# Silu, residual adds, row sums and score maxima of a fused patch, scan and attention kernel moved between engines

**Trace summary.** How to read it: one execution, slowest core, us unless ns; L and a number is a source line. 1 busy time by engine, 2 the same in 40 slices (tenths; PEclk the granted TensorE clock), 3 DMA queues, 4 the chain that set the end, 5 groups by cost and what they waited for, 6 DMA issues and landing times.

```text
span 353.7 us, 4873 instructions; the slowest of 8 cores (347.2 to 353.7 us)
## 1 busy us (share of the span) xinstructions
PE 301.8 (85%) x1758; PEld 219.9 (62%) x1758; DVE 229.5 (65%) x411; ACT 172.4 (49%) x346; POOL 84.7 (24%) x71
## 2 busy tenths in 40 slices
PE   3796757655668969979978999899999999999997
PEld 2664423222436735545646777587879788979996
DVE  2545997999899989996366554566165033747652
ACT  1128727696424416514152252846962416586770
POOL 0160464654465454504020050200002002000000
PEclk9999699898998998995689999958999999999999
DMA  7914588962866974300000000002004200022231
GB/s 185 316 47 58 144 125 119 119 98 69 205 146 125 194 152 65 68 0 2 0 3 0 0 2 0 2 0 89 4 0 158 67 1 3 2 88 90 69 93 25
DMA packets 15652, 25.94 MB, mean 73 GB/s; under 512 B 1864, under 2 KB 12276, under 8 KB 15628
## 3 DMA queue, kind: packets, MB, share of 16 engines
q1 hardware_dynamic: 15416, 25.51, 33.1%
q10 hardware_dynamic: 212, 0.12, 0.1%
HBM read 25.12 MB, written 0.51 MB: 72 GB/s over the span
## 4 chain that ended last, share of the span: by engine, by line
PE 52%; DVE 23%; DMA 9%; issue 9%; POOL 4%; SPq 1%; ACT 1%; DVEq 0%; POOLq 0%; ACTq 0%
PE P L542 12%; DVE ring L1176 9%; DMA bc<-state_rows 7%; DVE P L1167 6%; PE P L609 5%; PE P L749 3%; PE P L547 3%; PE P L548 2%; DVE mf L1225 2%; PE P L772 2%; DMA pT<-in_patches 2%; PE P L773 2%; PE P L774 2%; POOL ring L1315 2%; PE P L750 2%
## 5 line engine op out<-in xcount | busy, mean ns | idle before, releaser
L1315 POOL TENSOR_TENSOR ring<-ring,bc 128x846 f32<-128x846 f32 x32 | 58.5, 1828 | 73.9 <-DVE P L1167 71.3
L609 PE MATMUL P<-ring,ident 128*128 128x462 f32 (+1 forms) x128 | 61.3, 611 | 16.4 <-POOL ring L1315 16.4
L1176 DVE TENSOR_TENSOR_SCAN ring<-abar,P 128x852 f32<-128x852 f32 x32 | 61.6, 1926 | 0.7
L782 ACT ACTIVATE abar<-dt,negA 128x282 f32<-128x282 f32 x96 | 43.0, 520 | 26.2 <-DVE ring L1176 26.1
L609 PEld LDWEIGHTS P<-ring,ident 128*128 128x128 f32 x128 | 25.4, 213 | 41.1 <-POOL ring L1315 26.6
L782 ACT ACTIVATE ge<-P,vec 128x282 f32<-128x282 f32 x48 | 23.6, 499 | 30.0 <-PE P L753 29.8
L1167 DVE TENSOR_TENSOR P<-zu,bc 128x846 f32<-128x846 f32 x32 | 33.6, 1048 | 4.2 <-DMA bc<-state_rows 2.2
L1290 POOL TENSOR_TENSOR sm<-sm,half 128x6 f32<-128x6 f32 (+1 forms) x8 | 10.9, 1368 | 85.8 <-DVE sm L984 40.3
L1279 DVE SCALAR_TENSOR_TENSOR h0n<-P,comb,h0n 128x192 f32<-128x192 f32 (+1 forms) x24 | 9.7, 410 | 26.7 <-PE P L542 13.5
L542 PE MATMUL P<-ew,ge 128*128 128x192 f32 (+1 forms) x144 | 25.7, 330 | 0.0
L542 PEld LDWEIGHTS P<-ew,ge 128*128 128x128 f32 (+1 forms) x144 | 20.2, 161 | 4.4 <-DVE h0n L1279 0.6
(11 more groups left out here) (191 smaller groups left out, 634.4 us busy)
## 6 DMA issues: line engine op xcount, KB each, us to landing
bc<-state_rows SPq DMA_DIRECT2D x32, 282.0 KB, 5.9
ew<-in_ew SPq DMA_DIRECT2D x6, 768.0 KB, 5.3
ew<-in_ew SPq DMA_DIRECT2D x6, 576.0 KB, 5.3
w_mw<-in_mw SPq DMA_DIRECT2D x1, 768.0 KB
pT<-in_cw SPq DMA_DIRECT2D x2, 288.0 KB, 4.1
w_mw<-in_mw SPq DMA_DIRECT2D x1, 576.0 KB
w_wgf<-in_wgf SPq DMA_DIRECT2D x1, 512.0 KB, 6.6
w_wup<-in_wup SPq DMA_DIRECT2D x1, 512.0 KB, 7.7
```

What stands on the lines that cost most here:

```text
L609: last = mm(P[:, bank + i, 0:MD * GB * (cols.stop - cols.start)], ident[:, :], h[:, :, cols], start=(k == 0), stop=(k == S - 1))
L782: return nc.scalar.activation(out_, in_, func, **kw)
L1176: T.tensor_tensor_scan(ring[:, j % NRING, :], abar[:, j % NABAR, :], bx_in_psum(), 0.0, ALU.mult, ALU.add).then_inc(s_h.sem, 1)
L1315: Q.tensor_tensor(v, v, b_or_c(j, 1), ALU.mult).then_inc(s_hc.sem, 1)
```

**Old kernel.**

| | before |
|---|---|
| three runs | 357.3 us median (356.33 to 386.99) |
| the profiled execution | 355.54 us |
| its span, slowest core | 353.7 us (the eight: 347.2 to 353.7) |
| PE busy | 301.8 us (85%) |
| DVE busy | 229.5 us (65%) |
| ACT busy | 172.4 us (49%), of it 14 table loads, 18.0 us |
| POOL busy | 84.7 us (24%) |
| chain that ended last | PE 52%, DVE 23%, DMA 9%, issue 9% |
| residual add on VectorE | 347 ns for one 128 x 192 tile |
| scaling after the RMS norms on VectorE | 584 ns for one 128 x 192 tile |

**Reference program.**

```python
h  = concat(conv16x16(x) + pos, txt)          # 64 + 77 = 141 tokens of 192
x0 = layernorm(h); hn = rmsnorm(x0, w1)
z  = (hn @ Win.T) * sigmoid(hn @ Wgate.T)     # 384 wide
y  = selective_scan(z) + D * z                # 16 states
x1 = x0 + y @ Wout.T
hf = rmsnorm(x1, wf)
h  = h + x1 + silu(hf @ Wg.T) * (hf @ Wup.T) @ Wdn.T
x3 = layernorm(h)                             # then the second layer:
q, k, v = split(layernorm(x3, g1, b1) @ Win.T + b)      # 12 heads of 16
x  = x3 + softmax(q @ k.T / 4) @ v @ Wo.T + bo
x  = x + gelu(x @ mw1 + mb1) @ mw2 + mb2
xm = layernorm(x, g2, b2)
out = h + x + sum_e comb_e * (gelu(xm @ W1_e + b1_e) @ W2_e + b2_e)   # 4 experts, top 2
```

**Change tried.** Silu is applied by ScalarE in one operation, where Tanh was, and VectorE is left with one product instead of two; the up weights are no longer halved. For group A alone, the residual of the output projection and of the down projection is added by TensorE, as one more product with the identity, and ScalarE copies the sum out; ScalarE also scales A's first RMS norm. The row sums are gathered on 32 partitions (12 heads, repeated), inverted there, and spread by a second product. The maxima are added by one more product per head inside the second scores; the `pl` unit and its addition on VectorE go. The two constant matrices for this are made on GpSimd. The lists of all four engines are in a new order.

```diff
 PE, old placement
-                elif kind == "pl":
-                    pe.wait_ge(e_mt.sem, e_mt.at(g, k + 1))
-                    for m in range(MH):
-                        last = mm(P[:, bank + m // 3, LE * (m % 3):LE * (m % 3) + LE], place[:, m, :], mT[:, :],
-                                  start=True, stop=True)
 PE, second scores
-                        last = mm(P[0:n, bank + a, LE * c:LE * c + LE], kr[r, m, sample, k0:k0 + n],
-                                  qr[r, m, sample, :], start=True, stop=True)
+                        dst = P[0:n, bank + a, LE * c:LE * c + LE]
+                        mm(dst, kr[r, m, sample, k0:k0 + n], qr[r, m, sample, :], start=True, stop=False)
+                        last = mm(dst, place[:, 2 * m + a, 0:n], mT[:, :], start=False, stop=True)
 PE, residuals (wout and down pass old=... for group A)
+                if old is not None:
+                    last = mm(P[0:rows, bank, 0:E], ident[0:rows, 0:rows], old[0:rows, t, :], start=False, stop=True)
 PE, row sums
-                    mm(P[:, bank, 0:MC * L], pick[:, :], cs[:, :, :].rearrange("p a l -> p (a l)"), start=True,
-                       stop=True).then_inc(s_sum.sem, 1)
+                    for slab in range(MC):
+                        last = mm(P[32:64, bank, 0:L], pick[:, slab, :], cs[:, slab, :], start=(slab == 0), stop=(slab == MC - 1))
+                    last.then_inc(s_sum.sem, 1)
+                elif kind == "sp":
+                    pe.wait_ge(s_rec.sem, s_rec.at(g, k + 1))
+                    for slab in range(MC):
+                        last = mm(P[:, bank, L * slab:L * slab + L], spread_out[:, slab, :], inverse[32:64, k, :],
+                                  start=True, stop=True)
 ACT
-                    A(gf[:, k, :], P[:, bank, 0:N], ACT.Tanh, scale=0.5).then_inc(s_tg.sem, 1)
+                    A(gf[:, k, :], P[:, bank, 0:N], ACT.Silu).then_inc(s_tg.sem, 1)
+                elif kind == "wout":
+                    A(xa[g][0:rows, k, :], P[0:rows, bank, 0:E], ACT.Copy).then_inc(e_wo.sem, 1)
+                elif kind == "dn":
+                    A(h0[g][0:rows, k, :], P[0:rows, bank, 0:E], ACT.Copy).then_inc(e_wd.sem, 1)
+                elif kind == "scale1":
+                    for t, (t0, rows) in enumerate(TILES):
+                        A(hn[g][0:rows, t, :], xa[g][0:rows, t, :], ACT.Copy, scale=sms[1][g][0:rows, 2, t:t + 1]
+                          ).then_inc(s_norm[1].sem, 1)
 DVE
-                    link(T.scalar_tensor_tensor(out=v, in0=v, scalar=1.0, in1=P[:, bank, 0:N], op0=ALU.add,
-                                                op1=ALU.mult))
                     T.tensor_tensor(v, v, P[:, bank + 1, 0:N], ALU.mult).then_inc(e_gu.sem, 1)
-                elif kind == "pl":
-                    T.tensor_tensor(v, v.bitcast(F32),
-                                    P[:, bank:bank + 2, 0:3 * LE].rearrange("p h (m l) -> p h m l", l=LE)[:, :, :, 0:L],
-                                    ALU.add).then_inc(e_nm.sem, 1)
+                elif kind == "rec12":
+                    T.reciprocal(inverse[32:64, k, :], P[32:64, PLACES["sum", g, k][0], 0:L]).then_inc(s_rec.sem, 1)
-                    link(T.reciprocal(inverse[:, :, :], P[:, bank, 0:MC * L].rearrange("p (a l) -> p a l", l=L)))
-                    T.tensor_tensor(v, halves_of(inverse), halves_of(cs), ALU.mult)
+                    T.tensor_tensor(v, halves_of(shares), halves_of(cs), ALU.mult)
```

More of the change, by code:

```diff
@@ L46 @@
 VW = 2 * HD
+HALF = 71
 MC = H * VW // 128
@@ L69 @@
            "wv": (2, E), "wo": (MC, E), "mw1": (2, HID), "mw2": (MM, E), "gw": (2, NEXP)}
-BEHIND = {3: ("attn", ["place", "split"]), 5: ("attn", ["wqk"]), 7: ("attn", ["wv", "pick", "mb2"]), 9: ("attn", ["wo"]),
+BEHIND = {3: ("attn", ["split"]), 5: ("attn", ["wqk"]), 7: ("attn", ["wv", "pick", "mb2"]), 9: ("attn", ["wo"]),
           S + 1: ("mlp", ["mw1"]), S + 3: ("mlp", ["mw2"]), S + 4: ("mlp", ["gw", "eb2", "earlier"])}
@@ L73 @@
          "ffn": ["wout", "wgf", "wup", "wdn"],
-         "attn": ["place", "split", "wqk", "wv", "wo", "pick", "mb2"],
+         "attn": ["split", "wqk", "wv", "wo", "pick", "mb2"],
          "mlp": ["mw1", "mw2", "gw", "eb2", "earlier"]}
@@ L107 @@
 BANKS = {"conv": 1, "tr": 2, "z": 2, "xp": 1, "dt": 1, "sum_s": 2, "wout": 1, "gu": 2, "dn": 1, "qp": 1, "qk": 1, "v": 1,
-         "S": 2, "mt": 1, "pl": 2, "S2": 2, "ctx": 1, "sum": 1, "ow": 1, "m1": 1, "m2": 1, "gate": 1, "cbt": 1, "b2": 1,
+         "S": 2, "mt": 1, "S2": 2, "ctx": 1, "sum": 1, "sp": 1, "ow": 1, "m1": 1, "m2": 1, "gate": 1, "cbt": 1, "b2": 1,
          "e1": 1, "eo": 1}
@@ L153 @@
     PE_: in_order(
[L154 to L158, removed]
@@ new lines @@
+        "A.conv B.conv A.tr A.z*3 B.tr A.xp A.dt*3 B.z*2 A.sum_s B.z A.sum_s B.xp B.dt*2 A.sum_s*4 B.dt "
+        "A.sum_s*10 A.wout*3 B.sum_s*2 A.tr B.sum_s A.gu*4 B.sum_s A.dn*3 B.sum_s*3 A.tr B.sum_s A.qp*2 A.qk*2 "
+        "A.qp B.sum_s A.qk*2 B.sum_s A.qk A.v A.qk*2 A.v A.qk*3 A.v A.qk*2 B.sum_s A.S*2 B.sum_s A.S*2 B.sum_s "
+        "A.v A.mt A.S2*2 A.S B.sum_s A.S A.S2*2 A.S B.sum_s A.S A.ctx A.mt B.sum_s A.S2 A.sum B.wout A.S2 B.wout "
+        "A.S2 B.wout A.S2 A.sp A.ctx A.sum B.tr A.sp B.gu*2 A.ow B.gu A.ow*2 B.gu A.tr B.dn A.m1*2 B.dn A.m1*4 "
@@ new lines @@
+        "B.dn A.m2*3 B.tr B.qp B.v B.qk*2 B.qp B.qk A.tr B.qk B.qp B.qk B.v A.gate B.qk*2 A.e1 B.qk A.e1 B.qk B.v "
+        "A.e1 B.v A.e1 B.qk*2 A.cbt A.e1 B.qk A.b2 A.e1 A.b2 A.e1 B.S A.e1 B.S A.e1 B.S A.e1 B.S A.e1 A.b2 B.S "
+        "A.eo B.mt B.S A.e1 B.S2 B.S A.eo B.S2*3 B.S A.eo B.mt B.ctx B.S2 B.sum A.e1 B.S2*2 A.e1 B.S2 A.e1 B.sp "
[3 rows of a table added]
+    ACT_: in_order(
+        "A.tr A.z*3 B.tr A.xp A.dt*2 A.dtend A.dec*3 B.z*2 A.dec B.z A.dec B.xp A.dec B.acc A.dec B.dt A.dec*2 "
+        "B.acc B.dt A.dec*2 B.acc A.dec B.dt B.dtend A.dec*4 B.dec*2 A.setup B.dec*2 A.wout*3 B.dec*2 A.scale1 "
+        "A.tr B.dec A.gu*4 B.dec A.dn B.dec A.dn*2 B.dec*2 A.tr B.dec A.qp*2 B.dec A.qk A.qp B.dec A.qk*4 A.v "
+        "A.qk*2 A.v A.qk*4 A.v A.qk B.dec A.mt A.v A.S2*2 B.dec A.S2*2 A.ctx A.mt A.S2*4 A.ctx B.tr B.gu*4 A.tr "
+        "A.m1 A.w1 A.m1*2 A.w1 A.m1*3 B.tr B.qp B.qk B.v B.qk*2 B.qp A.tr B.qk B.qp B.qk B.v B.qk*2 A.e1 B.qk "
+        "A.e1 B.qk A.gate A.e1 B.v A.e1 B.qk A.e1 B.qk*2 B.v A.e1*6 A.w1 B.mt A.e1 B.S2*4 B.mt A.w1 B.ctx B.S2*4 "
+        "A.e1*2 B.ctx A.e1*3 B.tr A.e1 B.m1*4 A.e1 B.m1*2 A.e1*5 B.tr B.w2 B.e1*3 B.gate B.e1*5 B.w2 B.e1*2 B.w1 "
+        "B.e1*6 B.w1 B.e1 B.w2 B.e1*5 B.w2 B.e1*2"),
@@ new lines @@
+    DVE_: in_order(
+        "A.conv A.norm A.scale B.conv B.norm A.z B.scale A.z*2 A.x1 B.x1 A.neg A.dt*2 A.dtend A.bx A.rec A.bx "
+        "A.rec B.z A.bx A.rec A.bx B.z A.rec B.z A.bx A.rec A.bx A.rec A.bx A.rec A.bx A.rec A.bx A.rec A.bx "
+        "A.rec A.bx A.rec A.bx A.rec B.dtend A.bx A.rec A.bx A.rec A.bx A.rec A.bx A.rec B.bx B.rec B.bx A.y "
+        "B.rec B.bx B.rec A.norm B.bx B.rec B.bx B.rec B.bx A.gu*2 B.rec B.bx A.gu*2 B.rec B.bx B.rec B.bx A.norm "
+        "B.rec A.scale B.bx B.rec B.bx A.qp B.rec A.qp B.bx A.qp B.rec B.bx B.rec B.bx B.rec A.S*4 B.bx B.rec "
+        "B.bx A.S*2 B.rec A.S*2 B.y A.rec12 B.wout*3 B.norm A.sum B.scale A.rec12 A.sum A.x3 B.gu*2 A.ow*2 B.gu "
+        "A.ow B.gu B.dn*2 A.w1*2 B.dn B.norm A.m2*2 B.scale A.m2 A.norm B.qp A.scale B.x3 B.qp A.xs B.qp A.gate "
+        "A.top A.cbt A.b2 B.S A.b2 B.S*4 A.b2 B.S A.w1 B.S*2 A.eo*2 B.rec12 B.sum A.eo B.rec12 B.sum A.eo A.w1 "
+        "B.ow*3 A.eo*2 B.m2*3 B.norm A.eo B.scale A.eo B.xs A.eo B.w2 A.eo B.gate B.gl*3 B.top A.eo*2 B.cbt "
+        "B.gl*2 B.b2*2 B.gl*3 B.b2 B.eo B.w2 B.gl B.eo B.gl B.w1 B.gl B.eo B.gl*3 B.eo*2 B.gl B.w1 B.eo B.gl*2 "
+        "B.w2 B.gl B.eo B.gl*4 B.w2 B.gl*2 B.eo*5"),
@@ L185 @@
     POOL_: in_order(
-        "A.norm B.norm A.acc A.hc*16 B.hc*2 A.norm A.h0w B.hc*6 A.norm B.hc*8 B.norm B.h0w B.norm A.x5 A.norm "
-        "A.h1x B.x5 B.norm B.h1x")}
+        "A.norm B.norm A.acc A.place A.hc*16 A.gather B.hc*2 A.norm B.hc A.h0w B.hc*5 A.norm B.hc*8 B.norm A.x5 "
+        "B.h0w B.norm A.norm A.h1x B.x5 B.norm B.h1x")}
 PLACES = place_banks()
@@ L210, in link @@
         self.eng.wait_ge(self.rises.sem, self.k)
-MEMSETS = 16
+MEMSETS = 17
 TOKEN_LOADS = GB * (len(BLOCKS) - 1)
@@ L248, in early_fusion_program @@
         half = sb("half", 128, 2, NT)
-        place = sb("place", 2 * H, MH, 128, dtype=F32R)
+        place = sb("place", 2 * H, H, HALF, dtype=F32R)
         split = sb("split", 128, 4, 128, dtype=F32R)
-        pick = sb("pick", 128, 128)
+        pick = sb("pick", 128, MC, 32)
+        spread_out = cut(W["wdt"][32:64, 0, :], 0, MC, 128)
         h0n, h0, xa, hn = (sbs(n, 128, NT, E) for n in ("h0n", "h0", "xa", "hn"))
@@ L267, in early_fusion_program @@
         cl = gf[:, 0:MD, :]
-        cs, inverse = (cut(gf[:, :, :].rearrange("p a n -> p (a n)"), MC * L * i, MC, L) for i in range(2))
```

(115 more changed lines are left out.)

20 lines of the change are left out of this document (removed), and 8 rows, old and new, of the table ORDER.

**Forecast.** VectorE was taken to bound the second group's scan and TensorE the stretch behind it. Terms -4 - 1.5 - 0.5 + 3 gave -3 us, perhaps 1 us more from the new order: 353.5 us, range 347.5 to 358.5 us.

**After the run.** Run time went up by 14.5%.

| | before | after |
|---|---|---|
| median | 358.26 us (356.33 to 386.99, four runs) | 409.81 us (407.87 to 412.41, four runs) |
| ratio to before | | 1.1445, 95% interval 1.1389 to 1.1501 |
| span of the slowest core | 353.7 us | 407.2 us |
| second scores, 16 units, each from its first product to the next instruction's start | 9.4 us (96 products) | 52.2 us (192 products) |
| last recurrence of the scan starts at | 162.1 us | 163.2 us |

What follows compares the result with a forecast made beforehand.

Steps and rivals of the forecast that it cites:

- The step that failed: Second scores: the dropped placement, 0.81 us a sample, is repaid by 24 small products of 0.058 us, 1.4 us.
- The sum: Whole kernel: -4 - 1.5 - 0.5 + 3, so -3 us, and perhaps 1 us more from the new order.
- The scan stage: Second group's scan, VectorE setting the pace: about 5 us of its work goes to ScalarE, 4 us of it counted.
- The division: Attention: the reciprocal of 128 x 423, 2805 ns, becomes one of a third of the length, near 0.95 us.
- the wait behind it: Attention: with a second multiplication of 0.71 us, the wait shrinks about 1 us; 1.5 us counted in the first group.
- The way to the other side: TensorE, at granted clock 0.83 from 140 to 170 us, does 7 us added work slowly: 361 us; no separate chance.

**Why the prediction was wrong.**

**The main cause.** The second scores became a strict alternation of 64-row products (scores) and 24-row products (which place the maxima). When the number of rows changes each time, TensorE starts its next product 0.21 us after the last, 0.32 us at the lower clock, where the score products alone had taken 0.058 us each. The sixteen units of second scores, of six heads each, grew from 9.4 to 52.2 us, on the engine that sets the end there. With the 24 rows padded by zeros to 64, and no product taken away, they took 11.1 us and the kernel 351.1 us instead of 409.8. With this part of the change alone, the kernel before took 411.0 us. With the old placement put back and the rest of the change kept, it took 361.9 us.

The Trainium skill, "TensorEngine Tiling (Array Packing)", section Key Properties, says that a change of the tiling mode, and not just of the tile, drains TensorE. If 64 and 24 rows are two such modes, the runs agree: grouping the same products by height brought the sixteen units to 14.9 us, and sending the placing products to another bank left 0.21 us between products of alternating height. In the traces the weight load of a product of another height starts only with the product itself, 0.21 us behind the last load; between like products it starts 0.06 us ahead of its product.

**The step that failed.** The placing products were priced as "24 small products of 0.058 us, 1.4 us" a sample, 5.6 us in all. The price was taken from six products in a row with the same height. Measured, the second scores cost 42.8 us more than before (52.2 - 9.4). The 37 us above the price are the larger part of the 56 us between the forecast, 353.5 us, and the result, 409.8 us. The sum also had no term for the clock that this order would cost.

**The clock.** Another 17.6 us came with it: the padded kernel is 58.7 us faster than the changed one (409.8 - 351.1), of which 41.1 us lie in the second scores. From 140 to 170 and from 170 to 200 us the changed kernel was granted 0.72 and 0.61 of the full clock, a mix of the levels 2.4 and 1.2 GHz, though TensorE was recorded busy for 59.5 of those 60 us; the padded one was granted 0.94 and 1.00 there in its first trace, 0.94 and 0.83 in its second. Work that the change does not touch then runs slowly: six output products of the second group took 2.22 us together where they took 1.17 us in the padded kernel. In all, the 1690 products outside the second scores kept TensorE busy for 307.6 us (359.8 - 52.2) in the changed kernel and for 291.3 us (302.4 - 11.1) in the padded one, which is 16.3 of the 17.6 us.

**The scan stage was about right.** VectorE was to lose about 5 us of work there, of which 4 us would count. By the medians of the eight cores, the last recurrence starts at 161.0 us before and at 154.2 us in the padded kernel, 6.8 us earlier (the slowest core, at 158.9 us, is the latest of the eight). Two pieces of this are not the 4 us. In the kernel before, two units of maxima stood ahead of that recurrence, 2.4 us from their start to its start, that the new order puts behind it; and one addition of the placement, 1.0 us, is gone (start us, us):

```profile
156.66 1.03 DVE L1234 TENSOR_TENSOR qr<-qr,P 128x846 fp32r<-128x846 f32 x1
...
159.69 2.09 DVE L1225 TENSOR_REDUCE mf<-P 70x6 f32<-70x846 f32 x2
...
162.13 1.93 DVE L1176 TENSOR_TENSOR_SCAN ring<-abar,P 128x852 f32<-128x852 f32 x1
```

That leaves about 3.4 us, an estimate from these rows, against the 4 us of the forecast. In the changed kernel the last recurrence starts at 161.8 us, no earlier than before, though the new order holds there too. The waits on VectorE between 140 and 200 us say why (us in total, times, longest):

```profile
DVE mf L1254 <- PE P L677: 15.1, 6, 5.0
```

Of these, 7.4 us lie ahead of the last recurrence, where the kernel before waited for 0.8 us. The first scores, whose maxima VectorE takes, stand among the slow second scores in TensorE's list, and the last recurrences stand behind those maxima in VectorE's: the gain was made and given back.

**The division was right for the reciprocal, not for the wait behind it.** The reciprocal was put at 0.95 us and took 1.04 us. But the second product that now stands behind it, put at 0.71 us, kept VectorE waiting for 1.14 to 1.93 us where nothing else stood between, in three such places of the padded kernel's two traces. From the start of the reciprocal to the start of the multiplication it took 2.84 us before and 2.17 to 2.96 us there: a gain of 0.7 us at most, where about 1 us was forecast. Silu costs one table load more, 15 instead of 14, of 1.28 us each.

**The sum without the failed step was nearly right, in part by luck.** Forecast was a gain of 3 to 4 us; the padded kernel gains 5.4 us. Two of its sizes were off in opposite ways: the wait behind the division shrank by less than forecast, and the padded placing products were cheaper, with second scores that cost 1.7 us more than before and not 5.6 us. With the placement put back in its old form the kernel took 361.9 us, ratio 1.011, and gained nothing. What it gained up to the last recurrence was lost behind it, where it took 199.4 us and the kernel before 191.6 us. Its placement stood where it had been put by hand, and TensorE was busy for only 25.5 of 30 us from 140 on; so what the rest of the change is worth without the new placement stays open.

**The way to the other side was named too small.** It was that TensorE does the added work at a low clock, 361 us. It took the clock as given by the stage and asked for the price of products, not for that of their order.

**It could be read from the kernel before, by starts.** There the products that split the queries are 32 rows high and stand in twos between 128-row ones, at a granted clock of 1.00. Below them, at the same clock, are 128-row products of the same 282 columns among their like (start us, us):

```profile
215.45 0.39 PE L638 MATMUL P<-qk_hi,split 32*128 32x282 f32 x1
215.69 0.28 PE L639 MATMUL P<-qk_lo,split 32*128 32x282 f32 x1
215.91 0.74 PE L547 MATMUL P<-hT,w_wqk 128*128 128x282 f32 x2
...
279.66 0.29 PE L750 MATMUL P<-x_lo,first_hi 128*128 128x282 f32 x1
279.79 0.29 PE L751 MATMUL P<-x_hi,first_lo 128*128 128x282 f32 x1
279.92 0.29 PE L752 MATMUL P<-x_lo,first_hi 128*128 128x282 f32 x1
```

From the start of the first 32-row product to the 128-row one behind both it takes 0.46 us. Among their like, two would take 0.26 us. The other 0.20 us are the price of two changes of height, without the wait before the first. So a change costs at least 0.10 us, and the 192 that the change makes cost at least 19 us, an estimate from these rows: enough to turn the forecast round. The durations in the chain of waits do not show it, since the ends of products are modelled there. It gives the two 0.32 and 0.13 us, and it gives nearly the same to 128-row products that stand behind 128-row ones (chain of the kernel before):

```profile
215.52 0.32 PE P L638
215.85 0.13 PE P L639
...
290.72 0.33 PE P L749
291.05 0.13 PE P L750
```

**What to carry to other kernels.**

A small matmul has the price of its neighbours: before interleaving products of different row counts, look in the trace for one such seam, take its price from starts and not from durations, and multiply by the number of new ones. Pad the shorter operand with zeros to the height of its neighbour, on the same rows, or put all products of one height behind each other; here either brought 52 us of scores down to 11 or 15. A merged step that saves a unit on two engines can be lost in the order of its instructions.

**What the runs showed of the hardware that had not been expected.**

- The seam does not scale with the clock: starts are 0.21 us apart at the higher level (granted 1.00 from 151.3 to 153 us of the changed kernel) and 0.32 us at the lower (0.50 from 154 to 156 us), a factor of 1.5 and not 2.
- A TensorE that is recorded as busy without a gap can still be granted a lower clock: 0.61 from 170 to 200 us with 30.00 of 30 us busy. Second scores of alternating height filled 13.6 us of them.
- Products on rows 0 to 63 and on rows 64 to 127 run side by side: in the padded kernel two start in every 0.07 us, one on each half, where one 24-row product on rows 0 to 23 starts in every 0.07 us of the kernel grouped by height. The score products of the kernel before came in such pairs too; the mean of 0.058 us that was read there holds 0.12 us behind the first pair and 0.16 us to the next kind.
- The same 24-row product starts 0.07 us behind one of its kind (170.98 and 171.05 us in the kernel grouped by height; 0.12 us when the one before is the first of its kind) and 0.21 us behind a 64-row one that stands alone. Where a row of six like products ends, the next kind starts 0.15 to 0.16 us behind the last: the seam is cheaper when it comes once in six.
